# Cross-attention on 8 cores: the start reordered by terms, six casts moved to ScalarE

### What does this kernel compute?

```python
B, S, C = 64, 256, 320; CA = 512; HEADS = 20; HD = 16
N_TXT, N_OBJ, N_OTH, N_IP = 77, 4, 4, 35      # of 120 context tokens
q = heads(x @ to_q_w)
h = sum(sdpa(q, heads(ctx_s @ k_w_s), heads(ctx_s @ v_w_s)) for s in (txt, obj, oth, ip))
# sdpa: softmax(q k^T / sqrt(HD)) v, one softmax for each of the four segments
out = merge(h) @ to_out_w + to_out_b + x
```

### What was edited?

The text keys of the first half are formed by half depth over all three tiles, term by term; the three image-key tiles now come together, ahead of the queries of batch 0, whose products are ordered by term as well. In `product` the term with the low part of the left operand comes before the one with the low part of the right, and each waits for its own part. ScalarE makes the high parts of six loads (`ACT_SPLITS`: both halves of the text key weights and of the text tokens, the image tokens and the image key weights). The tables of the steps are written at four times the resolution, with new values.

```diff
+ACT_SPLITS = SPLITS[:6]
-SOFTMAX = (478, 648, 847, 1020, ...
+SOFTMAX = (1860, 2564, 3356, 4080, ...
-SPLIT_AT = (356, 531)
+SPLIT_AT = (1456, 2312)
-V_AT = (-993, -177, -103, -21, 312, 331, 371, 376, 530)
+V_AT = (-4300, -2128, -1280, -424, 1248, 1304, 1380, 1944, 2168)
...
@@ TensorE
-                terms = ((0, 0), (0, 1), (1, 0))
+                terms = ((0, 0), (1, 0), (0, 1))
                 for at, (x, y) in enumerate(terms):
                     if at == 0:
-                        pe.wait_ge(raw_high, ...)
-                    if at == 1:
-                        pe.wait_ge(raw_low, split_number(item))
+                        high_ready(pe, item)
+                    else:
+                        pe.wait_ge(raw_low, split_number(item) - 2 + at)
...
+            def text_keys():
+                n = HALF * SEG[0][1]
+                def term(t, half, x, y):
+                    weight, src = (wk_hi, wk_lo)[x], (txt_hi, txt_lo)[y]
+                    for k in range(half * KC // 2, (half + 1) * KC // 2):
+                        last = nc.tensor.matmul(k_ps[KBANK[t]][:, 0:n], weight[:, k, t * P:(t + 1) * P], src[:, k, 0:n],
+                                                start=(x == y == k == 0), stop=(y == 1 and k == KC - 1))
+                    return last
+                high_ready(pe, TOK_A)
+                for t in range(NC):
+                    term(t, 0, 0, 0)
+                pe.wait_ge(raw_low, split_number(WK_TXT))
+                for t in range(NC):
+                    term(t, 0, 1, 0)
+                pe.wait_ge(raw_low, split_number(TOK_A))
+                for t in range(NC):
+                    term(t, 0, 0, 1)
+                high_ready(pe, TOK_A2)
+                for t in range(NC):
+                    term(t, 1, 0, 0)
+                    pe.wait_ge(raw_low, split_number(WK_TXT2))
+                    term(t, 1, 1, 0)
+                    pe.wait_ge(raw_low, split_number(TOK_A2))
+                    term(t, 1, 0, 1).then_inc(k_proj, 1)
+            def image_keys():
...
+                high_ready(pe, WK_IP)
+                pe.wait_ge(raw_low, split_number(TOK_IP))
+                for t in range(NC, KT_SMALL):
...
+                    term(t, 0, 0)
+                    term(t, 0, 1)
+                pe.wait_ge(raw_low, split_number(WK_IP))
+                for t in range(NC, KT_SMALL):
+                    term(t, 1, 0).then_inc(k_proj, 1)
             def early():
                 pe.wait_ge(cleared, CLEARS - 1)
-                for t in range(NC + 1):
-                    k_tile(t)
+                text_keys()
+                image_keys()
+                high_ready(pe, WQ)
+                pe.wait_ge(x_low, 2)
                 for c in range(NC):
-                    project_q(0, c)
+                    high_products(0, c)
+                pe.wait_ge(raw_low, split_number(WQ))
+                for c in range(NC):
+                    low_products(0, c)
                 small_keys()
-                for t in range(NC + 1, KT_SMALL + 1):
-                    k_tile(t)
+                k_tile(KT_SMALL)
@@ ScalarE
+            def high_raw(item):
+                raw_ready(act, item)
+                for land, high, _ in split_views(item):
+                    last = nc.scalar.activation(high, land, ACT.Copy)
+                last.then_inc(act_high, 1)
             def early():
+                for item in ACT_SPLITS[:5]:
+                    high_raw(item)
                 high_k(0)
+                high_k(1)
+                high_raw(WK_IP)
+                high_x(0)
                 mid_k(0)
-                high_x(0)
-                for t in range(1, NC + 1):
+                mid_k(1)
+                for t in range(2, KT_SMALL):
                     high_k(t)
                     mid_k(t)
                 for c in range(NC):
                     high_q(0, c)
@@ VectorE
             def early():
                 dve.wait_ge(zeroed, R)
-                high_raw(WK_TXT)
-                high_raw(TOK_A)
-                low_raw(WK_TXT)
...
+                for item in (WK_TXT, TOK_A, WK_TXT2, TOK_A2, TOK_IP):
+                    low_raw(item)
                 rest_of_k(0)
-                high_raw(WK_IP)
+                rest_of_k(1)
                 low_raw(WK_IP)
-                rest_of_k(1)
                 high_raw(WQ)
+                rest_of_k(2)
                 low_raw(WQ)
-                rest_of_k(2)
-                rest_of_k(NC)
+                for t in range(NC, KT_SMALL):
+                    rest_of_k(t)
                 high_raw(TOK_B)
                 low_raw(TOK_B)
```

More of the change, by code:

```diff
@@ L81 @@
 LATE_SPLITS = SPLITS[9:]
+ACT_SPLITS = SPLITS[:6]
 def split_number(item):
     return SPLITS.index(item) + 1
[L91 to L100, removed]
+LOADS = (-776, -536, 740, 1072, 2380, 2908, 3520, 4220)
+INPUTS = (-1456, -84, 1424, 2220, 2808, 3456, 4272, 4844)
+QUERIES = (480, 908, 1656, 2376, 3108, 3840, 4536, 5244)
+KEYS = (304, 644, 1188, 2496, 3272, 4056, 4680, 5276)
+MAXIMUMS = (892, 1604, 2296, 3084, 3824, 4500, 5220, 5920)
+SOFTMAX = (1860, 2564, 3356, 4080, 4760, 5496, 6200, 6908)
+SUMS = (2752, 3468, 4208, 4840, 5560, 6264, 6964, 7700)
+WEIGHTS = (3520, 4252, 4964, 5684, 6380, 7068, 7788, 8448)
+OUTPUTS = (4856, 5988, 6464, 7208, 7924, 8432, 9268, 11468)
+RESIDUALS = (2748, 4556, 5632, 6992, 7552, 7796, 8636, 9488)
 def at(origin, *steps):
@@ L109 @@
 X_AT = at(INPUTS, 0)
[L110 to L128, removed]
-DENS = at(SUMS, 0)
[L130 to L147, removed]
-RES_LOAD = at(RESIDUALS, 0)
-VALUE_LOAD = 314
-WO_LOAD = -1217
-SPLIT_AT = (356, 531)
[L153 to L157, removed]
@@ L158 @@
-V_AT = (-993, -177, -103, -21, 312, 331, 371, 376, 530)
-V_PAD = (-1814, -1013, -691, -245, 346, 381, 408, 504, 545)
-V_STORE = (-793, -271, 5, 322, 394, 448, 459, 542, 618)
-BEGIN, END = -1834, 3156
+X_LOW = at(INPUTS, -84)
+Q_AT = at(QUERIES, 0, 148, 224)
+Q_HIGH = at(QUERIES, 164, 244, 312)
+Q_LEFT = at(QUERIES, 24, 72, 220)
+Q_MID = at(QUERIES, 276, 332, 368)
+Q_LOW = at(QUERIES, 200, 288, 304)
+Q_LOAD = at(QUERIES, 320, 348, 348)
+K_LOAD = at(KEYS, 0, 92)
+MAX_AT = at(MAXIMUMS, 0, 148, 232, 312, 408)
@@ new lines @@
+MAXIMA = at(MAXIMUMS, 132, 228, 304, 408, 580)
+MAX_HIGH = at(MAXIMUMS, 580)
+MAX_LEFT = at(MAXIMUMS, 504)
+MAX_MID = at(MAXIMUMS, 640)
+MAX_LOW = at(MAXIMUMS, 508)
+MT_AT = at(MAXIMUMS, 636)
+MT_COPY = at(MAXIMUMS, 776)
+M_LOAD = at(MAXIMUMS, 680)
+SCORES = at(SOFTMAX, 0, 4, 156, 164, 284, 320, 388, 420, 544, 592)
+EXPS = at(SOFTMAX, 108, 144, 276, 276, 412, 464, 548, 568, 712, 720)
+DENS = at(SUMS, 0)
+DEN_COPY = at(SUMS, 148)
+INVERT = at(SUMS, 336)
+INV_HIGH = at(SUMS, 372)
+INV_LEFT = at(SUMS, 240)
@@ new lines @@
+INV_MID = at(SUMS, 500)
+INV_LOW = at(SUMS, 272)
+INV_STACK = at(SUMS, 472, 512, 592)
+NORMS = at(WEIGHTS, 0, 84, 112, 180, 260, 416, 420, 500, 508, 588)
+NORMALISE = at(WEIGHTS, 192, 272, 308, 352, 404, 520, 520, 592, 680, 720)
+V_LOAD = at(WEIGHTS, -632)
+V_FILL = at(WEIGHTS, -444)
+ATTENDS = at(WEIGHTS, 460, 748, 872)
+T_COPY = at(WEIGHTS, 584, 884, 1108)
+T_LOW = at(WEIGHTS, 512, 832, 952)
+BIAS_AT = at(OUTPUTS, -240)
+O_AT = at(OUTPUTS, 0, 192)
+FINISH = at(OUTPUTS, 184, 360)
+OUT_STORE = at(OUTPUTS, 388)
@@ L163 @@
+RES_LOAD = at(RESIDUALS, 0)
+VALUE_LOAD = 1696
+WO_LOAD = -2644
+SPLIT_AT = (1456, 2312)
+K_AT = (-6000, -1356, -104)
+KEY_HIGH = (-6496, -160, 36)
+KEY_REST = (-6480, -144, 52)
+KEY_MID = (-2768, 572, 768)
+KEY_LOW = (-2752, 588, 784)
+V_AT = (-4300, -2128, -1280, -424, 1248, 1304, 1380, 1944, 2168)
+V_PAD = (-7044, -3004, -2240, -1972, 1484, 1488, 2164, 2284, 2424)
+V_STORE = (-3248, -876, 256, 660, 1620, 1736, 2208, 2372, 2428)
+BEGIN, END = -7064, 11896
 CHUNKS = ((0, 8), (8, 16), (16, HEADS))
@@ L297, in cross_attention @@
         raw_in = ring("raw_in", WO + 1)
-        raw_high, raw_low, proj_low = sem("raw_high"), sem("raw_low"), sem("proj_low")
+        act_high, dve_high = sem("act_high"), sem("dve_high")
+        raw_low, proj_low = sem("raw_low"), sem("proj_low")
         small_in = sem("small_in")
@@ L345, in raw_ready, with high_ready @@
             eng.wait_ge(raw_in[item], 16)
+        def high_ready(eng, item):
+            n = split_number(item)
+            if item in ACT_SPLITS:
+                eng.wait_ge(act_high, n)
+            else:
+                eng.wait_ge(dve_high, n - len(ACT_SPLITS))
         def v_stores(i, v):
@@ L600, in t_bank_free, with high_products @@
                     pe.wait_ge(t_copied, 3 * b + x + 1)
[L602 to L607, removed]
+            def high_products(b, c):
                 col = slice(c * P, (c + 1) * P)
@@ L613, in project_q, with low_products @@
                         nc.tensor.matmul(q, wq_hi[:, k, col], x_lo[:, k, :], start=False, stop=False)
+            def low_products(b, c):
+                col = slice(c * P, (c + 1) * P)
+                q = q_bank(b, c)[:, 0:S]
                 for k in range(NC):
@@ L618, in next_q @@
```

(66 more changed lines are left out.)

### What does the profiler show before the change?

The page is one execution under the profiler, slowest core; times in us unless marked ns, Lnnn a source line. Parts: engine busy times, 40 slices in busy tenths (PEclk is TensorE's granted clock), DMA queues, the critical chain, the costliest instruction groups (busy, mean ns, idle before and its releaser), DMA issues.

```text
span 230.2 us, 5072 instructions; the slowest of 8 cores (225.1 to 230.2 us)
## 1 busy us (share of the span) xinstructions
PE 192.8 (84%) x1887; PEld 148.5 (64%) x1887; DVE 154.7 (67%) x279; ACT 114.7 (50%) x279; POOL 117.1 (51%) x174
## 2 busy tenths in 40 slices
PE   0395999976875988678899799999999999897984
PEld 0194889965863485465775676786776758474553
DVE  2789544277266665467668767998898767687742
ACT  2022642241146578766574964877844957231220
POOL 2025845444628535496455776457650634455542
PEclk9999799999999799999799999999999999999999
DMA  6999984788796736838828367356442240523222
GB/s 151 271 292 272 279 202 141 161 239 229 212 244 193 207 90 184 191 99 222 163 59 244 110 194 204 86 140 169 128 91 84 53 150 11 169 69 109 87 61 114
DMA packets 31889, 36.67 MB, mean 159 GB/s; under 512 B 3964, under 2 KB 28756, under 8 KB 31864
## 3 DMA queue, kind: packets, MB, share of 16 engines
q1 hardware_dynamic: 30479, 34.93, 56.7%
q10 hardware_dynamic: 1385, 1.41, 2.0%
HBM read 15.87 MB, written 3.85 MB: 86 GB/s over the span
## 4 chain that ended last, share of the span: by engine, by line
PE 55%; DMA 15%; DVE 11%; SPq 9%; issue 5%; ACT 3%; POOL 1%; ACTq 0%; DVEq 0%
PE r_ps L745 6%; PE t_ps L694 6%; PE r_ps L673 6%; PE a_ps L634 6%; DMA q_stack<-q_part 5%; DMA wip_land<-in_wk 5%; PE b_ps L661 5%; PE t_ps L681 5%; SPq L511 4%; SPq L499 4%; DVE m_sb L997 3%; DMA q_stack<-m_t 3%; PE q_ps L611 3%; PE q_ps L709 2%; PE b_ps L745 2%
## 5 line engine op out<-in xcount | busy, mean ns | idle before, releaser
L997 DVE TENSOR_REDUCE m_sb<-a_ps 128x8 f32<-128x616 f32 x80 | 46.1, 618 | 28.2 <-PE a_ps L634 28.1
L1011 DVE TENSOR_TENSOR p_sb<-r_ps,p_sb 120x512 f32<-120x512 f32 x80 | 52.4, 682 | 13.8 <-PE r_ps L673 13.4
L859 ACT ACTIVATE p_sb<-b_ps 120x512 f32<-120x512 f32 x80 | 44.7, 598 | 9.2 <-PE b_ps L661 8.7
L673 PE MATMUL r_ps<-inv_stack,bcast_sb 96*120 96x256 bf16 x160 | 31.1, 284 | 2.7 <-DVE p_sb L1011 1.9
L661 PE MATMUL b_ps<-q_stack,k_stack 108*120 108x256 bf16 x160 | 28.9, 284 | 3.6 <-ACT p_sb L859 2.1
L634 PE MATMUL a_ps<-k_stack,q_stack 96*128 96x120 bf16 x320 | 23.7, 217 | 9.2 <-DVE m_sb L1000 6.0
L1112 POOL TENSOR_TENSOR q_rest<-q_rest,q_part 128x256 f32<-128x256 f32 x24 | 17.2, 721 | 21.1 <-ACT q_rest L835 21.1
L634 PEld LDWEIGHTS a_ps<-k_stack,q_stack 96*128 96x128 bf16 x320 | 18.1, 98 | 15.0 <-DVE m_sb L1000 8.9
L673 PEld LDWEIGHTS r_ps<-inv_stack,bcast_sb 96*120 96x120 bf16 x160 | 17.4, 134 | 11.8 <-issue 5.3
L661 PEld LDWEIGHTS b_ps<-q_stack,k_stack 108*120 108x120 bf16 x160 | 18.1, 136 | 9.1 <-ACT p_sb L859 6.2
L1183 POOL TENSOR_TENSOR att_lo<-t_raw,att_hi 128x256 fp32r<-128x256 f32 x24 | 17.6, 732 | 11.3 <-ACT t_raw L906 11.2
(11 more groups left out here) (142 smaller groups left out, 385.5 us busy)
## 6 DMA issues: line engine op xcount, KB each, us to landing
q_stack<-q_part SPq DMA_DIRECT2D x48, 192.0 KB, 3.4
k_stack<-k_blk SPq DMA_DIRECT2D x46, 90.0 KB, 2.7
x_sb<-in_x_t SPq DMA_DIRECT2D x8, 384.0 KB, 5.4
xres<-in_x SPq DMA_DIRECT2D x8, 320.0 KB, 3.7
out<-xres SPq DMA_DIRECT2D x8, 320.0 KB, 2.8
inv_stack<-inv_part SPq DMA_DIRECT2D x24, 64.0 KB, 3.0
q_stack<-m_t SPq DMA_DIRECT2D x8, 144.0 KB
v_rows<-v_raw ACTq DMA_DIRECT2D x6, 160.0 KB, 2.7
```

The lines of the kernel that those rows point to most:

```text
L673: last = nc.tensor.matmul(r[:, h, :], bcast_sb[:, 4 * (g // 4) + j, :], inv_stack[:, i, g % 4, :], start=True, stop=True)
L859: nc.scalar.activation(p_sb[:, b % PB, 2 * u:2 * u + 2, :], score_bank(PAIRS * b + u), ACT.Exp, scale=SCALE).then_inc(exp_done, 1)
L997: nc.vector.tensor_reduce(dst(first, first + 1), src[:, :, :, at:at + n], AX.X, ALU.max)
L1011: nc.vector.tensor_tensor(both, norm_bank(PAIRS * b + u), both, ALU.mult).then_inc(p_done, 1)
```

### What were the times without the change?

| | |
|---|---|
| median of 3 runs | 233.89 us |
| time of the profiled execution | 232.14 us |
| span of its slowest core | 230.2 us |
| spans of the 8 cores | 225.1 to 230.2 us |
| TensorE busy | 192.8 us (84%) |
| VectorE busy | 154.7 us (67%) |
| ScalarE busy | 114.7 us (50%) |
| GpSimd busy | 117.1 us (51%) |
| DMA engines busy from 20 to 30 us | 0.96 |
| TensorE busy from 80 to 220 us | 127.18 of 140 us |

### Faster or slower?

New time over old: 0.9871, so faster.

The changed kernel takes 229.42 us (median of 4 runs, 227.89 to 231.25), the kernel before 233.81 us beside it. The ratio is 0.9871, 95% interval 0.9824 to 0.9919: faster by 1.3%. In the later sessions the kernel before took 230.0 to 234.0 us in the executions that the ratios use, and all ratios are to it.

A forecast was written before the change was run, and what follows sets the result against it. The prediction took the start to be held by a relay of casts, not one busy engine. Gains of 1.7 us (start) and 1.3 us (less idle) made 3.0 us off 233.9: likeliest 230.9 us, between 227.3 and 234.5.

The forecast's parts named there:

- The start brings 1.5 to 2 us: At the first product of the text keys' second half: 1.5 to 2 us gain, as object keys wait behind ScalarE's query conversions.
- The text keys end 4 us earlier: At the start: the text keys end some 4 us earlier, and the products of queries and image keys together too.
- TensorE idles ahead of the queries: At the start: TensorE idles 1.89 us ahead of the first query product, waiting for VectorE's low part of the query weights.
- ScalarE pays about 6 us for the casts: At the start: at 0.85 us for 768 columns, the casts of six loads cost ScalarE about 6 us.
- 1.3 us less idle at the image value tiles: Value product of the image weights: its 1.68 us wait for a low cast shrinks, about 1.3 us less idle.
- The order later is much as before: After the image value tiles: engine nearly full, order much as before, so an earlier start should carry to the end.
- Putting the last value tile behind the transpose: Before the first softmax: moving the last small value tile hides part of a 6.33 us transfer; its work stays to be done.
- The other side: Query conversions held back 3 us, softmax start 1.5 us later, stacked-query transfers waiting longer: near 236.5 us; slower by over 1%: 0.10.

### Why was the prediction right in its time and wrong in its sum?

The forecast was 230.9 us, from 227.3 to 234.5, faster by over 1% with a chance of 0.56. Measured: 229.42 us, ratio 0.9871. The main cause of the gain is double, in two parts of about the same size: the new order of TensorE's products at the start (the new start with the old tables has a ratio of 0.9919, 0.9841 to 0.9998) and the retimed order of the steps after it (the old start with the new tables, without their three moves near the first softmax, has 0.9907, 0.9859 to 0.9955). The three moves are the last image value tile behind the transpose of the maxima, the small segments' value loads behind the transfer of the maxima, and a low cast ahead of the last maxima. The casts on ScalarE aren't needed for the gain: with all of them back on VectorE the ratio is 0.987 (0.9807 to 0.9933). The parts add up to 1.7% where 1.3% was measured, within the intervals. The mean span of the eight cores gives 1.6 and 1.7 us for the two parts, and some 4 us for the whole change; with the old start the three moves add about 2 us to the new order (3.8 us for 1.7), so they are a likely third part.

- *The start brings 1.5 to 2 us, because ScalarE's conversions of the queries hardly move and the object keys wait behind them.* Right. The mark, the first product of the second half of the text keys, moved by 1.9 us in the median over the cores (1.41 us on core 3), and the start alone gave 1.9 us by its ratio. The query products came 1.0 us sooner in the median (1.56 us on core 3), their last conversion not at all (0.55 us on core 3), and TensorE stood 2.85 us ahead of the object keys on core 3 until a query bank was read out.
- *The text keys end 4 us earlier.* Right: in the mean over the cores the last text product of the three tiles ran out at 18.6 us before and 14.5 us after. Core 3 has less than the mean, 18.3 and 15.5 us.
- *TensorE idles ahead of the queries.* True, but less idle time isn't where the gain was. In the first tenth of the work the mean idle time went from 11.9 to 12.3 us; it moved from ahead of the queries to ahead of the object keys. What fell is the time of busy products above their spacing at full rate, from 5.1 to 3.6 us. The timelines of core 3 show where (start us, length, engine, operation). Before:

```profile
14.03 1.23 PE L745 MATMUL a_ps<-txt_hi,wk_hi 128*128 128x308 f32 x4
15.06 1.03 PE L745 MATMUL a_ps<-txt_lo,wk_hi 128*128 128x308 f32 x4
15.92 0.73 PE L745 MATMUL a_ps<-txt_hi,wk_lo 128*128 128x308 f32 x4
16.49 0.73 PE L745 MATMUL b_ps<-txt_hi,wk_hi 128*128 128x308 f32 x4
```

After:

```profile
11.23 1.23 PE L796 MATMUL a_ps<-txt_lo,wk_hi 128*128 128x308 f32 x4
12.26 0.70 PE L796 MATMUL b_ps<-txt_lo,wk_hi 128*128 128x308 f32 x2
12.78 0.47 PE L796 MATMUL a_ps<-txt_hi,wk_hi 128*128 128x308 f32 x2
13.08 0.45 PE L796 MATMUL a_ps<-txt_hi,wk_lo 128*128 128x308 f32 x2
```

  Four products take 1.03 us from start to start (14.03 to 15.06) until 15 us before, and 0.57 us (15.92 to 16.49) from then on. After the change the full rate is there from about 12.8 us (two in 0.30 us). TensorE had worked without a break since 8.02 us there, and since 11.81 us before. On the eight cores the full rate comes at 15.1 to 17.6 us before and at 9.6 to 13.1 us after, so that 23 of the 36 text products lay ahead of it in the mean, and then 16. A later stretch at half rate did not go away on core 3, it only moved: the granted clock was 0.50 from 22.6 to 25.8 us before, over the queries behind their wait of 1.89 us, and 0.50 from 26.6 to 29.8 us after, over the object keys behind the wait of 2.85 us.
- *ScalarE pays about 6 us for the casts.* Right: they take 5.88 us in all on each core, and its busy time rose by 5.9 us on the slowest cores (114.7 to 120.6). One cast of the same data took 0.79 us on VectorE and 1.14 us on ScalarE, both on core 3:

```profile
12.04 0.79 DVE L1047 CAST ip_hi<-ip_land 128x1120 fp32r<-128x1120 f32 x1 [0.28 <-DMA ip_land<-in_ctx_ip]
```

```profile
12.23 1.14 ACT L1020 ACTIVATE ip_hi<-ip_land 128x1120 fp32r<-128x1120 f32 x1 [1.95 <-DMA ip_land<-in_ctx_ip]
```

  The first is of before, the second of after; both waited for the same load, so that here the engine hardly mattered. The Trainium skill, page "Trainium Architecture — The Big Picture", section "The five engines, in one table", has VectorE up to about 3 times faster per element in simple arithmetic; here it is 1.4 times, so the direction agrees and the size stays below that bound.
- *1.3 us less idle at the image value tiles.* About half of it on core 3. Its waits there were 0.97 and 1.68 us before, and 0.33, 0.97 and 0.73 us after: 2.65 for 2.03. Over the cores it was 2.7 for 1.7, so the term was too large by 0.3 us in the mean. The low cast took 2.45 us on core 3 where it had taken 1.48, and a new wait of 0.73 us came up for the copy of a value tile, which stands behind casts and maxima in VectorE's order.
- *The order later is much as before, so the retimed tables add nothing of their own.* This is the step that failed. I read the tables' new numbers as the old ones at four times the resolution; the order along each engine changed in dozens of places, on TensorE nearly all of them from the first softmax on, and it was not compared. With the old start and without the three moves it gave 2.2 us. The forecast's sum was 3.0 us, 1.7 from the start and 1.3 from less waiting at the image value tiles, and the ratio gives 3.0 us as well. That they agree is luck: the term put at nothing was worth 2.2 us, the 1.3 us came to 1.0 us of less waiting, which no run shows as a gain of its own at the end, and the parts overlap.
- *Putting the last value tile behind the transpose hides part of a transfer and leaves the work.* The softmax of batch 0 did start 5.4 us sooner in the median, and its transfer took 4.3 us where it had taken 5.1, with the value loads behind it (6.6 us with the loads alone put back ahead of it). By the ratios the tile's place is worth up to 0.8% (0.9949 with it put back, 0.9904 to 0.9993), and the loads' place 0.2% (0.9893), both within noise. That the work is only deferred isn't seen in the profiled executions: in the mean over the cores the softmax starts 4.3 us sooner and the cores end 4.7 us sooner, though the last tile's products, some 1.8 us, were still to be done.
- *The other side: conversions held back by 3 us, maxima 1.5 us late behind the cast, 236.5 us.* The time didn't come, and the conversions weren't held back. But the maxima were: from the first scores of batch 0 to its last maxima it was 11.2 us before on each core, and with the change 13.0 us on five cores and 11.6 us on three. It wasn't seen in the end, as the transpose then followed 2.4 us behind the maxima in the median and no longer 6.3 us, with the last value tile behind it. And the three moves alone on the kernel before did end slower, at a ratio of 1.0104: the loads of the small segments' value weights came late for the old place of the tile that uses them, with a wait of up to 2.85 us, and behind such waits part of the products ran at half rate (from 70 to 90 us the granted clock is 0.86 in the mean over the cores, for 0.99 before).

Open: which steps of the new tables carry the 2.2 us. TensorE's idle time fell by 1.4 us in the mean over the cores (31.3 for 32.7): by 1.4 us between 20 and 30% of the work, around the first softmax, and by 0.8 us in the last tenth, with 0.7 us more between 60 and 90%. Open, too, is how much each of the three moves is worth in the new order.

### What carries over to other kernels?

Where a table sets the order on each engine, lay the orders side by side before reading a change as mere renumbering; here the order that looked the same was worth as much as the restructured start. Measure an early start by what the next full engine sees: 4.5 us won at 5% of TensorE's work were 1.1 us at 10%, because the converting engine then set the pace. A transfer that the next stage waits for goes ahead of bulk loads, but only if the user of those loads moves back too. Look at the granted clock behind a new wait before you price it by its length alone. And where the slowest core changes from execution to execution, compare the mean span of the cores as well.

### What did the runs show that I had not expected?

- The start's gain was in TensorE's rate, not in its idle time: 5.1 to 3.6 us of excess in the first tenth of the work, against idle time of 11.9 and 12.3 us. The profile's granted clock reads 1.00 from 0 to 20 us in the kernel before, while its products there take 1.03 us for four until 15 us, and 0.57 us later. At the very start the spacing of equal products tells the rate better than that column.
- The same three moves saved 2.0 us at the start of the softmax's exponents and then cost 1% in the end when nothing else was moved. TensorE's idle time had not grown (32.4 for 32.7 us); the granted clock of the cores was lower in each of the four executions (0.964 to 0.972) than in any of eleven of the kernel before (0.973 to 0.984).
- One subtraction of 1280 columns on VectorE took 1.48 us in the kernel before. In the changed one it took 2.45 us on the five cores on which a GpSimd subtraction of the next queries' inputs had begun before it and a second followed, and 1.49 us on the three on which none had. No run changes this alone.
